# The key bias of a graph attention kernel, moved from a TensorE product to ScalarE and VectorE

## What was changed

TensorE no longer multiplies a bias row into the keys. ScalarE takes the keys out of PSUM in two halves and adds `bk` as a column bias. VectorE then adds `nodes * key_shift` to each half in SBUF, where `key_shift` is `ln1_bias @ Wk` as a column. The node flags are loaded to all 128 partitions and converted there. GpSimd builds no bias rows and sets no constant rows. The scores wait for VectorE's add (`E_shifted`), the values' products for ScalarE's copy (`E_key`).

```diff
-            sp.dma_start(node_rows_i[0:2, :], nodemask.rearrange("(a n) -> a n", a=1).broadcast_to([2, N])).then_inc(node_in, 16)
+            sp.dma_start(node_rows_i[:], nodemask.rearrange("(a n) -> a n", a=1).broadcast_to([P, N])).then_inc(node_in, 16)
...
-            load_row(bkr, bk, bias_in)
+            load_col(bk_col, bk, bias_in)
...
-            pool.memset(nodes[:].bitcast(F32), 0.0).then_inc(nodes_made, 1)
-            pool.wait_ge(nodes_made, 1)
-            pool.memset(nodes[0:4, :].bitcast(F32), 1.0).then_inc(nodes_made, 1)
...
-            def biases():
...
-            pool.wait_ge(nodes_made, 2)
-            pool.tensor_scalar(nodes[0:2, :], node_rows_i[0:2, :], 1, None, ALU.is_equal).then_inc(nodes_made, 1)
-            biases()
+            pool.tensor_scalar(nodes[:], node_rows_i[:], 1, None, ALU.is_equal).then_inc(nodes_made, 1)
...
-                for i, w in enumerate((wk, wv)):
+                for m in range(KC):
                     for c in range(KC):
-                        last = pe.matmul(pt[:, 0, i * D:(i + 1) * D], ln1b_col[:, c:c + 1].broadcast_to([P, P]), w[:, c, :],
-                                         start=(c == 0), stop=(c == KC - 1))
+                        pe.matmul(pt[:, 0, m:m + 1], wk[:, c, m * P:(m + 1) * P], ln1b_col[:, c:c + 1], start=(c == 0), stop=(c == KC - 1))
+                for c in range(KC):
+                    last = pe.matmul(pt[:, 0, D:2 * D], ln1b_col[:, c:c + 1].broadcast_to([P, P]), wv[:, c, :], start=(c == 0), stop=(c == KC - 1))
...
-                        pe.matmul(to, k_bias[:, cols], nodes[:, p * 2 * P:(p + 1) * 2 * P], start=True, stop=False)
                         products = [(wk_a, rows_a), (wk_b, rows_a), (wk_a, rows_b)]
...
             def project_values(p):
                 if pair(p):
-                    pe.wait_ge(E_key, p + 1)
+                    pe.wait_ge(E_key, KC * (p + 1))
...
                     if t == 0:
-                        pe.wait_ge(E_key, (r + 1) * BLK // 2)
+                        pe.wait_ge(E_shifted, KC * (r + 1) * BLK // 2)
...
-            act.copy(flat(bias_rows[:]), pt[:, 0, :]).then_inc(W_copied, 1)
+            act.copy(bias_row[:], pt[:, 0, D:2 * D]).then_inc(W_copied, 1)
+            act.copy(key_shift[:], pt[:, 0, 0:KC]).then_inc(W_copied, 1)
...
             def copy_keys(p):
                 if pair(p):
                     act.wait_ge(E_k, p + 1)
-                    act.copy(keyT[:, :, p * 2 * P:(p + 1) * 2 * P], pt[:, 1, :].rearrange("p (m n) -> p m n", m=KC)).then_inc(E_key, 1)
+                    if p == 0:
+                        act.wait_ge(bias_in, 16)
+                    for m in range(KC):
+                        act.activation(keyT[:, m, p * 2 * P:(p + 1) * 2 * P], pt[:, 1, m * 2 * P:(m + 1) * 2 * P], ACT.Identity, bias=bk_col[:, m:m + 1]).then_inc(E_key, 1)
...
+            def shift_keys(p):
+                if pair(p):
+                    if p == 0:
+                        dve.wait_ge(W_copied, 2)
+                        dve.wait_ge(nodes_made, 1)
+                    cols = slice(p * 2 * P, (p + 1) * 2 * P)
+                    for m in range(KC):
+                        dve.wait_ge(E_key, KC * p + m + 1)
+                        dve.scalar_tensor_tensor(out=keyT[:, m, cols], in0=nodes[:, cols], scalar=key_shift[:, m:m + 1], in1=keyT[:, m, cols],
+                                                 op0=ALU.mult, op1=ALU.add).then_inc(E_shifted, 1)
...
                 if s % 2 == 0:
+                    shift_keys((s - 4) // 2)
                     add_value_bias((s - 4) // 2)
...
                 if s == NT + 1:
                     mask_and_least(1, (2, 3))
                     mask_and_least(2, (0, 1))
+                    shift_keys(PAIRS - 1)
                     mask_and_least(3, (0,))
                     mask_and_least(2, (2, 3))
                     add_value_bias(PAIRS - 1)
```

More of the change, by code:

```diff
@@ L102, in build @@
         ln1s, ln1b, bvr = (sb(n, [P, D]) for n in ("ln1s", "ln1b", "bvr"))
-        ln1s_col, ln1b_col, bq_col = (sb(n, [P, KC]) for n in ("ln1s_col", "ln1b_col", "bq_col"))
+        ln1s_col, ln1b_col, bq_col, bk_col = (sb(n, [P, KC]) for n in ("ln1s_col", "ln1b_col", "bq_col", "bk_col"))
         node_i, node = sb("node_i", [P, NT], I32), sb("node", [P, NT])
@@ L122, in build @@
         context = sb("context", [P, TT, D])
[L123 to L127, removed]
         wo, shift_masked = sb("wo", [P, KC, D]), sb("shift_masked", [P, TT, D])
@@ L153, in build @@
         s2_row = sb("s2_row", [P, N], scope=graph)
-        nodes = sb("nodes", [P, N], F32R, graph)
+        nodes = sb("nodes", [P, N], scope=graph)
         wk_a, wk_b, wv_a, wv_b = (sb(n, [P, KC, D], F32R, graph) for n in ("wk_a", "wk_b", "wv_a", "wv_b"))
-        k_bias, bias_rows = sb("k_bias", [P, D], F32R, graph), sb("bias_rows", [P, 2, D], scope=graph)
+        key_shift, bias_row = sb("key_shift", [P, KC], scope=graph), sb("bias_row", [P, D], scope=graph)
         x_tile = sb("x_tile", [P, X_SLOTS, D], scope=graph)
@@ L197, in build @@
         B_mask, B_own, B_least, B_leaky, B_exp, B_T, B_a, B_b, B_av = sems("B_mask B_own B_least B_leaky B_exp B_T B_a B_b B_av")
-        E_inv, E_straight, E_bent, E_step, E_root, E_normed, E_turned, E_rows_a, E_rows_b, E_k, E_key, E_v, E_value = sems(
-            "E_inv E_straight E_bent E_step E_root E_normed E_turned E_rows_a E_rows_b E_k E_key E_v E_value")
+        E_inv, E_straight, E_bent, E_step, E_root, E_normed, E_turned, E_rows_a, E_rows_b, E_k, E_key, E_shifted, E_v, E_value = sems(
+            "E_inv E_straight E_bent E_step E_root E_normed E_turned E_rows_a E_rows_b E_k E_key E_shifted E_v E_value")
         Q_stats, Q_var, Q_root, Q_normed, Q_affine, Q_turned, Q_copied, Q_proj, Q_whole = sems(
             "Q_stats Q_var Q_root Q_normed Q_affine Q_turned Q_copied Q_proj Q_whole")
-        W_high, W_low, W_turned, W_copied, weight_parts_made, nodes_made, bias_made = sems(
-            "W_high W_low W_turned W_copied weight_parts_made nodes_made bias_made")
+        W_high, W_low, W_turned, W_copied, weight_parts_made, nodes_made = sems(
+            "W_high W_low W_turned W_copied weight_parts_made nodes_made")
         C_qk, C_least, C_probs, C_T, C_even, C_odd, C_av, C_contextT, C_turned, C_unscaled, C_recip, C_ctx = sems(
@@ L213, in build @@
         LATE = 4 * 16
-        BIASED = 11
         def after(eng, s, value):
@@ L320, in _ @@
                 if t == 6:
-                    sp.wait_ge(bias_made, BIASED)
+                    sp.wait_ge(W_copied, 2)
                     sp.dma_start(wo[:], Wo.rearrange("(c p) n -> p c n", p=P)).then_inc(late_in, 16)
@@ L326, in _ @@
             load_x(NT - 1)
-            sp.wait_ge(E_key, PAIRS)
+            sp.wait_ge(E_shifted, KC * PAIRS)
             sp.wait_ge(E_value, NT)
@@ L494, in project_queries @@
                 pe.wait_ge(Q_copied, 1)
-                pe.wait_ge(W_copied, 1)
+                pe.wait_ge(W_copied, 2)
                 pe.wait_ge(query_in, 48)
@@ L552, in project_keys @@
                         pe.wait_ge(W_low, 2 * KC)
-                        pe.wait_ge(nodes_made, 3)
-                        pe.wait_ge(bias_made, BIASED)
                         pe.wait_ge(Q_copied, 1)
@@ L562, in project_keys @@
                             for c in range(KC):
-                                last = pe.matmul(to, weight[:, c, cols], rows[:, c, :], start=False, stop=(i == len(products) - 1 and c == KC - 1))
+                                last = pe.matmul(to, weight[:, c, cols], rows[:, c, :], start=(i == 0 and c == 0), stop=(i == len(products) - 1 and c == KC - 1))
                     last.then_inc(E_k, 1)
@@ L933, in mask_scores @@
                     if t == SLOTS - 1:
-                        dve.wait_ge(nodes_made, 3)
+                        dve.wait_ge(nodes_made, 1)
                     dve.wait_ge(B_mask, t + 1)
@@ L993, in add_value_bias @@
                         t = 2 * p + k
-                        dve.scalar_tensor_tensor(out=value[:, t, :, 0:HD], in0=bias_rows[:, 1, :].rearrange("p (h d) -> p h d", d=HD), scalar=node[:, t:t + 1],
+                        dve.scalar_tensor_tensor(out=value[:, t, :, 0:HD], in0=bias_row[:].rearrange("p (h d) -> p h d", d=HD), scalar=node[:, t:t + 1],
                                                  in1=pt[:, 1, k * D:(k + 1) * D].rearrange("p (h d) -> p h d", d=HD), op0=ALU.mult, op1=ALU.add).then_inc(E_value, 1)
```

## The program it belongs to

```python
h = jnp.maximum(_layernorm(x), 0.0)
x = x + gat(adj, h, W, attn)              # softmax over neighbours, weighted sum, elu
h = jnp.maximum(_layernorm(x), 0.0)

hs = layer_norm(h, ln1_scale, ln1_bias)
hs = jnp.where(smask, hs, 0.0)            # smask: nodemask == 1, over nodes
k = hs @ Wk + bk
v = hs @ Wv + bv
logits = q @ k.T                          # per head, 8 heads of 32
logits = jnp.where(adj != 0, logits, -1e30)
ctx = softmax(logits) @ v
# then Wo, residual, layer norm and a feed-forward block
```

## Baseline

| | us |
|---|---|
| median of 2 runs | 315.62 (315.43 to 315.81) |
| profiled execution, device time | 315.12 |
| profiled execution, span of the slowest core | 313.3 |
| busy in the span: TensorE (PE) | 282.3 (90%) |
| VectorE (DVE) | 256.7 (82%) |
| ScalarE (ACT) | 199.8 (64%) |
| GpSimd (POOL) | 80.4 (26%) |
| chain that ended last: TensorE, VectorE | 77%, 12% |

### Its profile

One profiled execution on the slowest core, in us unless ns is written; L12 is line 12 of the kernel. 1 busy time (PEld: TensorE's weight loads), 2 busy tenths in 40 slices (PEclk: granted clock), 3 DMA queues, 4 the chain that ended last, 5 costly groups with the idle time before them and its releaser, 6 DMA issues.

```text
span 313.3 us, 6483 instructions; the slowest of 8 cores (309.2 to 313.3 us)
## 1 busy us (share of the span) xinstructions
PE 282.3 (90%) x2472; PEld 244.7 (78%) x2472; DVE 256.7 (82%) x561; ACT 199.8 (64%) x322; POOL 80.4 (26%) x90
## 2 busy tenths in 40 slices
PE   0599857989999999999999999988999999999696
PEld 0489746988999999999999999854566666677486
DVE  1886799999999999999999667777888888953771
ACT  1155667877778877777977763115669878697160
POOL 5224999700000000000000000040099800000300
PEclk9999987999999999999999999977999999999999
DMA  5879723788333443324000000001700000000000
GB/s 142 252 143 222 164 89 134 227 237 265 143 108 134 153 142 133 108 74 153 18 18 1 2 0 3 0 0 8 262 2 3 2 1 2 3 2 2 0 2 33
DMA packets 14162, 26.52 MB, mean 85 GB/s; under 512 B 3762, under 2 KB 11826, under 8 KB 12082
## 3 DMA queue, kind: packets, MB, share of 16 engines
q1 hardware_dynamic: 14132, 26.11, 28.5%
HBM read 25.85 MB, written 0.26 MB: 83 GB/s over the span
## 4 chain that ended last, share of the span: by engine, by line
PE 77%; DVE 12%; issue 5%; ACT 2%; DMA 2%; POOL 1%; DVEq 0%; ACTq 0%; POOLq 0%
PE pa L528 27%; PE pt L444 11%; PE pq L444 8%; PE pq L616 6%; PE pa L631 5%; PE pq L464 5%; PE pt L563 4%; PE pt L574 3%; DVE edge L937 3%; PE pt L728 2%; DMA x_in_rows<-in_x 2%; PE pa L737 2%; PE pa L597 1%; DVE edge_mask L923 1%; PE pa L473 1%
## 5 line engine op out<-in xcount | busy, mean ns | idle before, releaser
L528 PE MATMUL pa<-proj_a,weight_a 128*128 128x256 f32 x256 | 75.6, 295 | 4.6 <-issue 3.8
L528 PE MATMUL pa<-proj_a,weight_b 128*128 128x256 f32 x256 | 73.0, 285 | 0.0
L528 PE MATMUL pa<-proj_b,weight_a 128*128 128x256 f32 x256 | 73.0, 285 | 0.0
L528 PEld LDWEIGHTS pa<-proj_a,weight_a 128*128 128x128 f32 x256 | 49.5, 193 | 7.7 <-issue 7.7
L528 PEld LDWEIGHTS pa<-proj_b,weight_a 128*128 128x128 f32 x256 | 49.7, 194 | 0.0
L528 PEld LDWEIGHTS pa<-proj_a,weight_b 128*128 128x128 f32 x256 | 49.6, 194 | 0.0
L791 ACT CAST weight_a<-pq 128x1024 fp32r<-128x1024 f32 x32 | 32.6, 1017 | 23.3 <-PE pq L444 22.5
L852 ACT ACTIVATE ring<-ring,least 128x1024 f32<-128x1024 f32 x32 | 37.1, 1158 | 8.2 <-DVE least L1031 8.2
L402 POOL TENSOR_TENSOR brstd<-own_var,minus_half 128x1 f32<-128x1 f32 x16 | 8.8, 552 | 129.5 <-DVE own_var L974 129.5
L946 DVE TENSOR_TENSOR weight_b<-pq,weight_a 128x1024 fp32r<-128x1024 f32 x32 | 39.1, 1221 | 3.0 <-ACT weight_a L791 3.0
L1031 DVE CUSTOM_DVE_ANT_0 ring<-pq,mask,least 128x512 f32<-128x512 f32 x48 | 34.0, 747 | 7.5 <-PE pq L616 7.5
(11 more groups left out here) (164 smaller groups left out, 526.3 us busy)
## 6 DMA issues: line engine op xcount, KB each, us to landing
adj_in<-in_adj SPq DMA_DIRECT2D x16, 1024.0 KB, 6.3
x_in_rows<-in_x SPq DMA_DIRECT2D x4, 512.0 KB, 8.6
x_tile<-in_x SPq DMA_DIRECT2D x16, 128.0 KB, 3.1
w<-in_L_gnn_W SPq DMA_DIRECT2D x2, 1024.0 KB, 8.4
w<-in_L_gnn_W SPq DMA_DIRECT2D x1, 256.0 KB, 5.2
att<-in_L_gnn_attn SPq DMA_DIRECT2D x2, 128.0 KB, 6.1
target_rows<-in_L_gnn_h_target SPq DMA_DIRECT2D x1, 256.0 KB, 8.7
wk<-in_L_gnn_Wk SPq DMA_DIRECT2D x1, 256.0 KB, 3.4
```

Source lines behind the costliest of these rows:

```text
L528: last = pe.matmul(pa[:, t % 2, 0:D], weights[:, h, k * P:(k + 1) * P], rows[:, j, :], start=(j == 0 and i == 0), stop=(j == NT - 1 and i ...
```

## Forecast, written ahead of the run

TensorE and VectorE were taken as both full in the graph stage, TensorE alone bounding from 170 us. Terms 4.0 - 0.7 - 1.7 + 0.3 = 1.9 us slower gave 317.5 us, between 315.0 and 320.0.

## Timing with the edit

The edit cost 3.0% of the run time.

The changed kernel takes 325.12 us (median of 11 runs, 323.98 to 327.17) against 315.77 (10 runs): 1.0298 times as long, 95% interval 1.0265 to 1.033, or 9.4 us more. The forecast was 317.5, between 315.0 and 320.0. Any of these kernels falls into a slower state in some executions; the medians given are of all runs, the ratios of the runs outside that state.

The account below looks back on a forecast made before the run.

Parts of the forecast that it names:

- VectorE bounds the full stretch: Middle of the graph stage: TensorE and VectorE both full, 29.80 and 29.38 of 30 us, VectorE at least as limiting.
- five pairs with 0.8 us each: Full stretch of the graph stage: two added VectorE operations for each of pairs 0 to 4, 4.0 us slower.
- strongest way to the other side: Graph stage: VectorE runs ahead through three edge buffers, hiding the adds; all products and relief count, 312.3 us; no chance given.
- the later three fit in VectorE's room: From 170 us, no more masks made: VectorE busy 21.26 of 30 us, so the last three pairs' adds cost nothing.
- 0.40 us an operation: Each added VectorE operation over 128x256, priced by the nearest existing one: 0.40 us, so 0.8 us a pair.
- the last pair: Drain: the last keys' 0.59 us copy becomes two halves and two adds, less two products: 0.3 us slower.
- GpSimd's relief of VectorE: From 39 to 60 us GpSimd builds no bias rows; some five VectorE operations are no longer stretched: 1.7 us back.
- three pairs' bias products: Last three pairs of the graph stage: TensorE's removed bias products, 0.12 us each, save 0.7 us.
- the larger load of node flags: Early in the kernel: the node rows' load grows to 1 MB, expected to be hidden by queues ahead of need.

## Looking back

### Why the prediction was wrong

**The main cause.** VectorE's adds of the node term to the keys are the whole loss. With them alone left out the kernel took 315.5 us, 0.9967 times the kernel before (0.9926 to 1.0008), against 325.1 with them. They cost in two places. In the full part of the graph stage VectorE had hardly any idle time (29.38 of 30 us busy), and each pair's two adds lengthened the cycle of a pair by their own 0.79 us (18.86 to 19.65). In the drain after it, the seventh pair's two adds stood ahead of the low rows that the last keys' products need, ran three times as long beside GpSimd's additions, and left TensorE idle, after which it was granted half its clock. Below, the drain is the stretch from ScalarE's last copy of attention weights to its first copy of probabilities; it grew by 5.4 us in the mean of the cores, from 24.8 to 30.2, and that is the greater part of the loss.

**Right: VectorE bounds the full stretch, and about 4 us are lost there.** The forecast charged five pairs with 0.8 us each. From ScalarE's eighth copy of weights to its last, the stretch that holds these adds, it was 117.3 us with them and 113.3 without them, on every core: 4.0 us. TensorE's busy time from 110 to 140 us fell from 29.80 to 28.11 us of 30. So VectorE did not run far enough ahead to hide the adds; that was the forecast's strongest way to the other side, and it did not happen.

**Wrong: "the later three fit in VectorE's room".** This is the step that failed. The forecast charged the sixth to eighth pairs' adds nothing in the stage and the drain 0.3 us in all; the drain grew by 5.4 us. The room was read from 170 to 200 us, where VectorE was busy 21.26 of 30 us. The sixth pair falls there, the seventh doesn't: its adds come at 208 us, in the drain, where engines work in a chain with nothing else to do. A mean over another stretch says nothing about a place where an operation is the one that others wait for. With the seventh pair's adds moved to VectorE's next wait and nothing else changed, the kernel took 321.2 us, 4.0 less. With the adds of the seventh and the eighth pair left out it took 320.7 us, and its drain was 25.7 us, as in the kernel without any adds.

**Wrong: the length of an add there.** The forecast used 0.40 us an operation. In the drain the two took 2.73 us, because GpSimd's additions ran beside them: with GpSimd held back until they were done they took 0.87, and the kernel 321.6 us. The profile before had the sign: at the same place a normalising operation took 1.10 us beside GpSimd's first addition, and 0.41 elsewhere, while the value bias, one of whose inputs lies in PSUM, kept its 0.86 beside GpSimd's second. The Trainium skill's page "GPSIMD Engine Reference", section Specifications, says that GpSimd's SBUF interfaces are shared with VectorE and that there is contention with VectorE instructions "in a 2-port perf mode or with two SBUF inputs". The adds have two SBUF tensor inputs, and the trace agrees: 0.87 us alone, 2.73 beside GpSimd.

**Missing: TensorE's clock in the drain.** TensorE was idle for 3.45 us between 207.3 and 212.2 us (0.83 and 2.62 us in two waits for VectorE), was granted 0.50, the 1.2 GHz level of 2.4, from 210 to 223 us, and did the last keys' and values' products at that. With six more unused products in the idle time, and the waits as they were, the clock stayed at 1.00 and the kernel took 322.0 us. The drain was 24.0 us before on the four cores at full clock, about 27.3 on every core with the fillers, and 30.2 in the changed kernel's mean: the wait cost 3.3 us and the clock 2.9 more. The kernel before already lost 0.8 us to its clock there in the mean, so the clock's part of the drain's growth is 2.1 us. The Trainium skill's page "TensorE: Matmul & The Clock Gate", section What's actually happening, says that the default state is throttled and that activity releases it; the filled and the unfilled run agree.

**Mis-sized: the last pair.** The forecast had 0.3 us for the last keys' copy in halves and the adds behind it. From the last keys' copy to the first copy of probabilities it was 5.7 us before on cores at full clock, 6.0 with the copy in halves and no adds, and 6.5 with both: 0.8 us. Of the wait of 3.3 us in the drain the other 2.5 are the seventh pair's.

**Right in the sum, by luck in its parts: what was given back.** The forecast counted 1.7 us for GpSimd's relief of VectorE and 0.7 for three pairs' bias products, 2.4 in all. From the first to the eighth copy of weights, before any add, the stage was 2.1 us shorter than before (28.8 against 30.9). From the eighth to the last it was 0.3 us shorter once the adds were left out (113.3 against 113.6), about one pair's two products. In the drain the products gave nothing back: without adds it was 24.0 us on cores at full clock, as before. So the forecast for the stage, 4.0 - 0.7 - 1.7 = 1.6 us, came close: from the first to the last copy of weights it grew by 1.5 us in the mean of the cores (144.7 to 146.2). In the total time this gain does not show: the kernel without adds took as long as the kernel before within its interval, with a drain 0.9 us longer in the mean (25.7 against 24.8) and more cores at a lower clock in it. What the relief brings is seen in the mask with scores, 2.70 us before and 2.29 after:

```profile
34.38 1.23 DVE L893 TENSOR_SCALAR edge_mask<-adj_in 128x2048 bf16<-128x2048 int32 x1 [4.23 <-DMA adj_in<-in_adj]
...
35.88 5.38 POOL L361 TENSOR_SCALAR nodes<-node_rows_i 128x2048 f32<-128x2048 int32 x1
...
36.72 4.95 DVE L907 CUSTOM_DVE_ANT_0 edge<-s_row,edge_mask 128x2048 f32<-128x2048 f32 x1
...
44.49 2.29 DVE L907 CUSTOM_DVE_ANT_0 edge<-s_row,edge_mask 128x2048 f32<-128x2048 f32 x1
```

The first mask went the other way on this core: VectorE waited 4.23 us for its adjacency tile, and the mask then overlapped GpSimd's conversion of the node flags wholly and took 4.95 us, not 3.55. The start of the first weights' copy was later by 0.55 us in the mean of the cores (46.3 against 45.8). The forecast expected the larger load of node flags to be hidden. With the same load and no adds that start was 45.8 us again, and 46.1 to 46.8 in the other variants of the changed kernel, so these runs do not show that the load costs anything; it was not tried by itself.

**Left open.** The rest of the kernel behind the drain was 97.0 us against 95.9. It goes with the clock near the end: from 290 us on, the three cores after that were granted 0.98 or 0.99 needed 95.4 to 95.5 us, no more than the six before at 0.97 or 0.98 (95.5 to 96.1), while the five at 0.90 to 0.94 needed 97.2 to 98.3. Before, two cores were at 0.93. Why more cores fell there no run shows. In the kernel that kept only the first six pairs' adds this part was 97.2 us too, so the adds in the drain are not needed for it.

### What to carry to other kernels

Place an addition by what stands behind it in its engine's order, pair by pair: room in one stretch says nothing about the last iterations, where the pipeline drains and each operation is on the path. Price it there by the rows of that very place, and look for a longer duration of a neighbour beside GpSimd. Then ask what the other engine does in the new wait, since TensorE's clock can cost nearly as much again as the wait (2.9 us on 3.3 here). Moving work off TensorE to VectorE pays only where VectorE has room; here 0.24 us a pair of TensorE's time was traded for 0.79 of VectorE's.

### What the runs showed of the hardware

- A VectorE operation with two SBUF tensor inputs of 128x256 that takes 0.40 to 0.48 us alone took 1.3 to 1.4 us beside GpSimd operations on SBUF; the first of them ended with GpSimd's own (in the chain of the changed kernel the first add runs 1.26 us from 207.98, and GpSimd's addition runs 1.26 us from 207.99). One with an input in PSUM kept its 0.43.
- An unused product in plain 32-bit floats, 128x128 by 128x256, took 0.45 us (5.93 us for 13), where one in the reduced 32-bit type takes 0.12 in the chain. The Trainium skill's page "FP8 and Floating Point Precision", section TensorE Precision Notes, states that true FP32 makes four passes through the array; the ratio here, 3.8, agrees. With 35 and 20 more of them in TensorE's waits, more than these waits could hold, the kernel was 5.2 and 2.0 us slower than with none added; with six more it was 3.1 us faster.
- GpSimd's conversion of the node flags took 5.37 us on 2 partitions and 5.38 on 128.
